# A decoder of two post-norm layers on one core: a 2-byte copy out of PSUM walks one sequence after the other, with a new table of nominal times

## The chip, the cores and the metric

The kernel runs on one core of one Trainium2 chip. The metric is the device time of one execution in microseconds, from three runs. A core has TensorE (PE), which multiplies matrices into PSUM; VectorE (DVE), ScalarE (ACT) and GpSimd (POOL), which work on elements; and SyncE (SP), which here issues DMAs. Each engine takes its own instructions strictly in order, and the engines wait for each other by semaphores.

## The reference

Two decoder layers with a layer norm after each block, over 32 sequences of 64 tokens of 128 features. Layer 0 is a shaped causal attention of 16 heads, a cross attention of 16 heads, and a ternary FFN with a convolution. Layer 1 is a single-head attention with rotary positions, a cross attention of 16 heads, and a block of single-head attention followed by eight dense experts with softmax gates. Cut to the part that the changed copy belongs to:

```python
def _L0_ffn_ref(x, w1, conv_w, conv_b, w2):          # x: 32 x 64 x 128, hidden 512
    def act_quant(x):
        scale = 127.0 / jnp.clip(jnp.max(jnp.abs(x), axis=-1, keepdims=True), 1e-05)
        return jnp.clip(jnp.round(x * scale), -128, 127) / scale
    ...
    h = bit_linear(x, w1)                            # quantised x times ternary w1
    h = depthwise_conv1d(h.transpose(0, 2, 1), conv_w, conv_b)   # 3 taps along the sequence
    h = h.transpose(0, 2, 1)
    h = jax.nn.silu(h)
    return bit_linear(h, w2)                         # h quantised per token, w2 ternary
```

After both layers' attentions, the last block adds the experts' output, weighted by the gates, and the last layer norm gives the result.

## The kernel before

**Tiling.** The 2048 tokens are cut into 8 jobs of 256 tokens (four sequences, two tiles of 128 tokens). Even jobs are stream 0 and odd jobs stream 1. Each stream has its own buffers and its own PSUM banks pS, pT and pG (512 f32 a partition each), so two jobs are in work at a time, one about half a job ahead of the other. A third program is the experts of a finished job: 40 units for eight experts (four blocks of the hidden layer and one broadcast of the gate each), on the banks pZ and pY. A unit is three f16 matmuls (lines 1586 to 1588) or one (line 1600), a ScalarE step out of the bank (`hh` on line 1674, `gB` on 1665), and the f32 matmul down, line 1616, three units later.

**What sets the order.** Each engine's instruction stream is a merge (`in_time`) of generators: the set-up, eight jobs, eight experts' programs. A generator yields the nominal time of the piece that comes next; the piece with the least time is issued, then its generator runs to its next yield. The nominal time of a place in job n is START[n] + STRETCH[n] * (WHEN[place] + NUDGE[n][place] + after). The experts of job n start at the larger of at("end") + EXPERTS_AFTER[n] and the end of the experts before; their units follow in steps of UNIT[n]. The set-up's later pieces are at 20 + (t - 20) * SETUP. The times order the pieces; they start nothing: what an instruction waits for is its semaphores alone.

**The ternary FFN of a job** (places "quantise", "xq", "conv"). VectorE quantises x2 (lines 1409 to 1428), TensorE transposes it (819), ScalarE and VectorE split it into f16 parts (1067, 1238) in an order in which the two sequences of a tile are interleaved, so that a tap of the convolution is a shift by two columns. TensorE does the convolution as ten matmuls for each tile i = 0, 1 (all projections and the rest of `mm` are recorded on line 781). For each tile: ScalarE tanh (1177), VectorE the hidden value, its maximum, the scales and the scaled value (1440, 1443, 1447, 1453, 1454, 1459), ScalarE the conversion to bf16 integers `hqb` (1183), TensorE four bf16 transposes into the first 256 f32 columns of the tile's bank (966, with four small matmuls of the scales ahead), ScalarE the copy of these 512 bf16 a partition into `hqT` (1189, the changed one), TensorE the ternary matmul down into pG (four, on line 781, pG<-w2q,pt), and VectorE the sum into z (1464). `hqb` and `hqT` are one buffer for both tiles, so the second tile's conversion waits for the first's transposes, and its copy for the first's matmul down. Then follow a layer norm (DVE 1317 to 1331, with POOL's power on line 1517) and the transposes of the next block.

In PSUM the tokens of a tile lie interleaved, position 2s + b for token s of sequence b (h is the block of 128 hidden features, NB = 2, S = 64). In `hqT` they lie as b * 64 + s.

Of the kernel before, what the change touches and what calls it, by code (L numbers as in the profile page):

```python
# [8 lines left out]
BF16 = mybir.dt.bfloat16  # L9
# [5 lines left out]
B, S, D = 32, 64, 128  # L15
# [13 lines left out]
NB = P // S  # L29
# [5 lines left out]
HB = HIDDEN // P  # L35
# [32 lines left out]
START = [10.2, 79.825, 146.9, 214.15, 282.55, 350.95, 422.5, 490.075]  # L68
STRETCH = [1.4029, 1.3816, 1.3916, 1.412, 1.4212, 1.4301, 1.3891, 1.3926]
EXPERTS_AFTER = [1.5, -4.0, -4.0, -4.0, 0.9, -2.9, -4.0, 11.3]  # L70
UNIT = [1.391, 1.31, 1.313, 1.103, 1.445, 1.298, 1.229, 0.49]
SETUP = 1.0554
BEGIN = (0.0, 1.4, 3.8, 5.2)
GATES = 5.0
WHEN = {"load": -14.78, "k0": -7.89, "keys": 0.0, "values": 1.34, "spread0": 1.53, "mha0": 4.16, "k2": 14.27,
# [4 lines left out]
NUDGE = {  # L80
# [35 lines left out]
class Job:  # L116
# [12 lines left out]
    def then(self, after, units=0):  # L129

        return self.experts + after + units * UNIT[self.n]

# [350 lines left out]
def step_bank(k, s, i):  # L483

    return (bank_s(k, s), bank_t(k, s))[i % 2]
# [569 lines left out]
def job_scalar(nc, act, k, J):  # L1055

    s = J.s
# [813 lines left out]
```

## Time and profile before

| | |
|---|---|
| median of 3 runs | 764.77 us (761.98 to 766.14) |
| the profiled execution | 763.15 us |
| its span, first to last instruction | 761.4 us |
| busy: TensorE, VectorE, ScalarE, GpSimd | 633.5, 447.0, 408.3, 135.0 us |
| mean granted clock of TensorE | 0.898 of full speed |

All rows are of the one profiled execution. A row of a timeline begins with the start in microseconds from the span's start and the duration; brackets at its end give how long the engine was idle before and who released it. The names after the operation are output<-input. The span starts with some 20 us of loads, the experts of the last job run alone from about 721 us, and between these the two streams and the experts share the engines.

### The profile page before, as it was taken

Reading aid. Unit: us, or ns where it says so; the run is one execution under the profiler, and the core shown is the slowest. Engines: PE = TensorE matmul, PEld = TensorE weight load, DVE = VectorE, ACT = ScalarE, POOL = GpSimd, SP = SyncE. Lnnn points to the kernel's source line nnn. Section 1 sums busy time; section 2 is a strip of 40 time slices with the busy share of each in tenths; the row PEclk is TensorE's granted clock in tenths of the full one; section 3 lists DMA queues with packets and bytes.
Section 4 is the critical chain, followed back from the end, with each engine's and each line's share of the span. In section 5 each row is a group of like instructions: output and inputs, shape, how many; then the busy total and the mean of one; then the engine's idle time right before and its main releaser. Section 6 shows DMA issues by size and latency. Waiting matters only on the chain. (4 is left out here: it accounts for less than half of the span.)

```text
span 761.4 us, 14189 instructions
## 1 busy us (share of the span) xinstructions
PE 633.5 (83%) x5298; PEld 449.6 (59%) x5298; DVE 447.0 (59%) x1237; ACT 408.3 (54%) x842; POOL 135.0 (18%) x193
## 2 busy tenths in 40 slices
PE   4674678679997999789987998699987999689696
PEld 2451456357765676566755776476755776456464
DVE  5565567656666775377646665667556665543311
ACT  3242436456755674566655674465654575455353
POOL 3012132102022111112102202202102201111212
PEclk9656759789999999899998999799997999799888
DMA  6502312200012000110021000110021000000000
GB/s 202 147 1 72 119 51 79 62 30 29 2 35 63 16 15 15 49 35 29 2 63 36 29 2 16 41 43 29 3 62 36 29 2 1 8 1 1 8 0 8
DMA packets 35943, 27.99 MB, mean 37 GB/s; under 512 B 3801, under 2 KB 32481, under 8 KB 35874
## 3 DMA queue, kind: packets, MB, share of 16 engines
q1 hardware_dynamic: 35154, 25.65, 11.3%
q10 hardware_dynamic: 720, 1.44, 0.7%
q8 instruction: 42, 0.69, 0.4%
q14 instruction: 27, 0.22, 0.1%
HBM read 19.73 MB, written 7.34 MB: 36 GB/s over the span
## 5 line engine op out<-in xcount | busy, mean ns | idle before, releaser
L1674 ACT ACTIVATE hh<-pZ,cols 128x256 f32<-128x256 f32 x235 | 112.3, 478 | 104.7 <-PE pZ L1588 103.6
L1616 PE MATMUL pY<-hh,w2e 128*128 128x256 f32 x480 | 153.9, 406 | 1.5 <-DVE ym L1732 1.5
L1769 POOL TENSOR_TENSOR acc<-acc,ym 128x256 f32<-128x256 f32 x64 | 46.9, 733 | 293.7 <-DVE ym L1732 293.7
L1616 PEld LDWEIGHTS pY<-hh,w2e 128*128 128x128 f32 x480 | 76.6, 197 | 12.2 <-issue 2.0
L1586 PE MATMUL pZ<-x6h,w1e 128*128 128x256 f16 x235 | 65.5, 279 | 11.3 <-ACT hh L1674 7.9
L1517 POOL TENSOR_TENSOR rstd<-ve,half 128x2 f32<-128x2 f32 x40 | 28.3, 706 | 254.8 <-DVE ve L1324 254.6
L1115 ACT ACTIVATE pr<-sx 128x512 f32<-128x512 f32 x96 | 60.0, 628 | 20.0 <-DVE sx L1269 19.7
L871 PEld LDWEIGHTS pG<-vb,pt 128*64 128x64 f32 x1536 | 59.2, 148 | 10.1 <-issue 9.2
L1587 PE MATMUL pZ<-x6h,w1e 128*128 128x256 f16 x235 | 64.3, 274 | 0.0
L1588 PE MATMUL pZ<-x6h,w1e 128*128 128x256 f16 x235 | 64.3, 274 | 0.0
L871 PE MATMUL pG<-vb,pt 128*64 128x18 f32 x1536 | 63.0, 218 | 0.0
L1732 DVE TENSOR_TENSOR ym<-pY,gB 128x256 f32<-128x256 f32 x60 | 25.4, 423 | 64.0 <-PE pY L1616 63.9
L1261 DVE TENSOR_REDUCE mx<-pS 128x8 f32<-128x512 f32 x48 | 33.0, 688 | 23.3 <-PE pS L849 23.0
L1331 DVE TENSOR_SCALAR x<-z,mv,rstd 128x128 f32<-128x128 f32 x80 | 37.7, 513 | 15.0 <-POOL rstd L1517 14.8
L1586 PEld LDWEIGHTS pZ<-x6h,w1e 128*128 128x128 f16 x235 | 22.8, 97 | 36.1 <-ACT hh L1674 22.6
L781 PE MATMUL pS<-xT,wp 128*128 128x256 f32 x96 | 32.9, 442 | 7.5 <-DMA cT<-in_cT 5.7
L1665 ACT COPY gB<-pZ 128x256 f32<-128x256 f32 x59 | 22.7, 385 | 28.5 <-PE pZ L1600 27.7
L781 PE MATMUL pG<-w2q,pt 128*128 128x128 bf16 x64 | 8.1, 266 | 34.8 <-ACT pt L1189 34.8
L858 PE MATMUL pS<-consts,pr 128*128 128x128 f32 x192 | 31.4, 289 | 5.2 <-ACT pr L1115 5.2
L858 PE MATMUL pT<-consts,pr 128*128 128x128 f32 x192 | 32.0, 293 | 3.1 <-ACT pr L1115 3.1
L1261 DVE TENSOR_REDUCE mx<-pT 128x8 f32<-128x512 f32 x48 | 32.7, 681 | 3.1 <-PE pT L849 2.9
L1269 DVE TENSOR_TENSOR sx<-pT,mx 128x512 f32<-128x512 f32 x48 | 32.9, 686 | 0.7
(241 smaller groups left out, 1304.6 us busy)
## 6 DMA issues: line engine op xcount, KB each, us to landing
k_scratch<-kh SPq DMA_DIRECT2D x48, 128.0 KB, 1.8
ks<-k_scratch SPq DMA_DIRECT2D x96, 64.0 KB, 2.0
sx<-in_x SPq DMA_DIRECT2D x16, 128.0 KB, 2.8
stage<-in_w1e SPq DMA_DIRECT2D x8, 256.0 KB, 3.6
w2e<-in_w2e SPq DMA_DIRECT2D x8, 256.0 KB, 4.3
xT<-in_xT SPq DMA_DIRECT2D x8, 128.0 KB, 2.3
cT<-in_cT SPq DMA_DIRECT2D x8, 128.0 KB, 2.4
x<-in_x SPq DMA_DIRECT2D x8, 128.0 KB, 2.2
```

The costliest lines, as they stand in the source:

```text
L781: return nc.tensor.matmul(o, a, b, start=start, stop=stop)
L858: last = nc.tensor.transpose(step_bank(k, s, i)[:, p * P:(p + 1) * P], k.pr[:, s, n % 2, p * P:(p + 1) * P], ident)
L871: last = nc.tensor.matmul(G_[S * b:S * b + S, pair * VW:(pair + 1) * VW], k.pt[:, s, n % 2, tok], k.vb[m][:, SEQS * s + NB * t + b, pair, ...
L1115: nc.scalar.activation(k.pr[:, s, n % 2, :], k.sx[:, s, n % 2, :], ACT.Exp, scale=scale_mha).then_inc(k.exps[s], 1)
L1261: V.tensor_reduce(k.mx[:, s, n % 2, :], step_bank(k, s, i).rearrange("p (h s) -> p h s", s=S), AX_X, ALU.max).then_inc(k.shifted[s], 1)
L1331: V.tensor_scalar(dst[:, t, :], k.z[:, t, :], k.mv[:, t, 0:1], k.rstd[:, t:t + 1], ALU.subtract, ALU.mult).then_inc(k.ln_done[s], 1)
L1586: nc.tensor.matmul(o, a[0], b[0], start=start, stop=False)
L1587: nc.tensor.matmul(o, a[0], b[1], start=False, stop=False)
L1588: return nc.tensor.matmul(o, a[1], b[0], start=False, stop=stop)
L1616: nc.tensor.matmul(down_bank(k, J, e), k.w2e[:, cols], k.hh[:, e % 2, j, :], start=(j == 0), stop=(j == EB - 1)).then_inc(k.down_b, 1)
L1674: nc.scalar.activation(k.hh[:, e % 2, j, :], up_bank(k, J, n), ACT.Relu, bias=k.cols[:, B1COL + b:B1COL + b + 1]).then_inc(k.up_read, 1)
L1769: Q.tensor_tensor(k.acc[:], k.acc[:], k.ym[:, e % 2, :], ALU.add).then_inc(k.acc_done, 1)
```

## The change

Two edits. The copy on line 1189 moves the same 512 elements of each partition to the same places, but in another order: before, for each block h and token s the two sequences b in turn; after, for each h and b the 64 tokens of the sequence. So before, it reads densely and writes alternately to two places 64 elements apart; after, it writes densely and reads every second element. And the tables of nominal times have new numbers: START is 2.4 us later for every job, STRETCH[3], EXPERTS_AFTER, UNIT[6], UNIT[7], SETUP, WHEN and NUDGE differ as shown (NUDGE cut to four of its jobs).

```diff
@@ -65,51 +65,53 @@
 COPIES = ["x1", "o1", "x3", "sv0", "sp0", "so0", "x4", "o2", "x5", "sq1", "sk1", "sp1", "so1"]
 
 
-START = [10.2, 79.825, 146.9, 214.15, 282.55, 350.95, 422.5, 490.075]
-STRETCH = [1.4029, 1.3816, 1.3916, 1.412, 1.4212, 1.4301, 1.3891, 1.3926]
-EXPERTS_AFTER = [1.5, -4.0, -4.0, -4.0, 0.9, -2.9, -4.0, 11.3]
-UNIT = [1.391, 1.31, 1.313, 1.103, 1.445, 1.298, 1.229, 0.49]
-SETUP = 1.0554
+START = [12.6, 82.225, 149.3, 216.55, 284.95, 353.35, 424.9, 492.525]
+STRETCH = [1.4029, 1.3816, 1.3916, 1.408, 1.4212, 1.4301, 1.3891, 1.3926]
+EXPERTS_AFTER = [1.5, 7.2, -2.7, 2.3, 0.9, 7.4, 4.2, 3.4]
+UNIT = [1.391, 1.31, 1.313, 1.103, 1.445, 1.298, 1.244, 1.123]
+SETUP = 1.0806
 BEGIN = (0.0, 1.4, 3.8, 5.2)
 GATES = 5.0
-WHEN = {"load": -14.78, "k0": -7.89, "keys": 0.0, "values": 1.34, "spread0": 1.53, "mha0": 4.16, "k2": 14.27,
-        "ln0": 14.62, "x1": 17.2, "spread1": 19.35, "mha1": 21.21, "o1": 31.41, "y1": 32.58, "ln1": 32.34,
-        "quantise": 29.8, "xq": 37.17, "conv": 38.48, "ln2": 49.18, "x3": 51.55, "rope": 53.27, "sha0": 56.74,
-        "ln3": 62.36, "x4": 64.57, "spread2": 67.35, "mha2": 68.79, "o2": 78.99, "y2": 80.23, "ln4": 80.34,
-        "x5": 83.9, "sha1": 86.98, "x6": 95.08, "end": 97.52}
+WHEN = {"load": -16.6, "k0": -8.03, "keys": 0.0, "values": 1.13, "spread0": 1.53, "mha0": 4.16, "k2": 14.13,
+        "ln0": 14.2, "x1": 17.34, "spread1": 19.35, "mha1": 21.21, "o1": 31.27, "y1": 32.93, "ln1": 32.69,
+        "quantise": 29.8, "xq": 37.17, "conv": 38.48, "ln2": 49.18, "x3": 51.69, "rope": 53.27, "sha0": 56.74,
+        "ln3": 62.01, "x4": 64.43, "spread2": 67.35, "mha2": 68.79, "o2": 78.99, "y2": 80.23, "ln4": 80.27,
+        "x5": 83.9, "sha1": 86.98, "x6": 94.94, "end": 97.52}
 NUDGE = {
-    0: {"load": -2.94, "k0": -6.0, "values": 0.26, "spread0": -2.45, "mha0": 1.96, "k2": -3.69, "ln0": -2.94,
-        "x1": 5.79, "spread1": 4.76, "mha1": 0.7, "o1": 6.0, "y1": 1.12, "ln1": -3.2, "quantise": -4.13, "xq": 1.82,
-        "conv": 1.26, "ln2": -0.28, "x3": -0.35, "rope": -0.7, "sha0": -0.28, "ln3": -5.02, "x4": -0.21,
-        "spread2": -0.28, "mha2": -0.21, "o2": -0.28, "y2": 1.61, "ln4": 0.98, "x5": 0.42, "x6": -0.63},
...
-    4: {"load": 6.0, "k0": 0.28, "values": 0.42, "spread0": 0.7, "k2": 0.28, "ln0": -0.98, "x1": 0.21,
-        "spread1": -0.21, "mha1": -0.14, "o1": -0.35, "y1": -0.63, "ln1": -0.7, "quantise": -2.59, "conv": -0.35,
-        "ln2": -0.7, "x3": 0.49, "sha0": 0.7, "ln3": -1.68, "x4": 0.35, "spread2": 0.14, "mha2": -0.21, "o2": 0.7,
-        "y2": 0.21, "ln4": -5.65, "x5": 0.14, "sha1": -0.49, "x6": -0.35},
...
-    5: {"load": -5.65, "k0": 0.84, "values": -0.14, "spread0": -0.14, "k2": -0.14, "ln0": 1.61, "x1": 0.7,
-        "spread1": 0.42, "o1": 1.54, "y1": 1.05, "ln1": -0.42, "quantise": 5.44, "xq": 0.42, "conv": 0.21,
-        "ln2": 0.63, "x3": 0.21, "sha0": -0.07, "x4": 0.49, "spread2": 0.21, "o2": 0.14, "y2": -0.28, "ln4": 0.35,
-        "x5": 0.35, "sha1": 0.21, "x6": -1.33, "end": 2.54},
...
-    6: {"load": 4.2, "k0": 5.04, "values": -0.14, "spread0": 1.19, "k2": -0.49, "ln0": -0.7, "spread1": 0.21,
-        "ln1": 2.1, "quantise": -1.19, "xq": -0.35, "ln2": -0.07, "x3": 1.4, "rope": 0.7, "sha0": 0.49,
-        "ln3": -0.84, "x4": -0.14, "spread2": 0.35, "mha2": 0.14, "o2": 0.28, "ln4": 0.21, "x5": -0.7, "x6": 3.01,
-        "end": 0.91},
...
+    0: {"load": -2.85, "k0": -4.25, "values": -3.59, "spread0": -3.62, "mha0": 4.04, "k2": -1.24, "ln0": -3.9,
+        "x1": 3.83, "spread1": 3.85, "mha1": -0.91, "o1": 6.0, "y1": 6.0, "ln1": 0.65, "quantise": -2.68, "xq": 3.9,
+        "conv": 2.03, "ln2": 0.28, "x3": 0.49, "rope": -0.35, "sha0": -0.28, "ln3": -5.93, "x4": -1.4,
+        "spread2": -0.21, "mha2": -0.21, "y2": 0.49, "ln4": 1.05, "x5": 0.49, "x6": -0.21},
...
+    4: {"load": -1.56, "k0": -0.14, "values": 0.14, "spread0": 0.21, "k2": -0.07, "ln0": -1.26, "x1": 0.35,
+        "spread1": -0.35, "mha1": -0.56, "o1": 0.21, "y1": -0.35, "ln1": -0.49, "quantise": -1.33, "xq": -0.63,
+        "conv": -0.35, "ln2": -1.68, "x3": 0.42, "rope": -0.07, "sha0": 0.7, "ln3": 0.93, "x4": 0.91,
+        "spread2": 0.14, "o2": 0.84, "y2": 1.19, "ln4": 0.09, "x5": 0.07, "sha1": 4.34, "x6": 1.47},
...
+    5: {"load": 1.63, "k0": -0.14, "values": -0.4, "spread0": -0.07, "k2": -0.98, "ln0": 0.7, "x1": 0.07,
+        "spread1": 0.21, "o1": 0.63, "y1": 0.21, "ln1": 0.21, "quantise": -1.49, "conv": 0.98, "ln2": 0.63,
+        "x3": 1.33, "rope": 0.07, "sha0": 0.35, "ln3": -1.1, "x4": 0.7, "spread2": 0.14, "mha2": -0.56, "o2": -0.56,
+        "y2": -0.56, "ln4": 1.49, "x5": 0.7, "sha1": 0.21, "x6": -1.19, "end": -3.06},
...
+    6: {"load": -3.2, "k0": 5.18, "values": 0.28, "spread0": 1.68, "k2": -1.54, "ln0": 0.07, "x1": 0.35,
+        "spread1": 0.91, "mha1": 0.7, "o1": 0.7, "y1": 0.07, "ln1": 0.79, "quantise": 4.13, "xq": 0.49,
+        "conv": 0.21, "ln2": -0.35, "x3": 0.98, "rope": 0.77, "sha0": 0.49, "ln3": -0.49, "x4": -0.21,
+        "spread2": 0.28, "o2": 0.28, "ln4": 0.49, "x5": 0.14, "sha1": 0.14, "x6": 1.54, "end": -2.45},
...
@@ -1186,8 +1188,8 @@
         act.wait_ge(k.h_T[s], J.times(TS, i + 1))
         if i:
             act.wait_ge(k.down_done[s], J.times(TS, i))
-        nc.scalar.copy(k.hqT[s].rearrange("p h (b s) -> p h s b", s=S),
-                       step_bank(k, s, i)[:, 0:256].bitcast(BF16).rearrange("p (h s b) -> p h s b", h=HB, b=NB)).then_inc(k.h_copied[s], 1)
+        nc.scalar.copy(k.hqT[s].rearrange("p h (b s) -> p h b s", s=S),
+                       step_bank(k, s, i)[:, 0:256].bitcast(BF16).rearrange("p (h s b) -> p h b s", h=HB, b=NB)).then_inc(k.h_copied[s], 1)
 
     yield J.at("conv", 1.3)
     tanh(0)
```

## Rows read from the trace of the kernel before

**Rows 1.** The page, part 1: busy us (share of the span) xinstructions.
```profile
PE 633.5 (83%) x5298; PEld 449.6 (59%) x5298; DVE 447.0 (59%) x1237; ACT 408.3 (54%) x842; POOL 135.0 (18%) x193
```

**Rows 2.** What TensorE waited for: us in total, times, longest.
```profile
PE pG L781 <- ACT pt L1189: 34.8, 16, 2.5
PE pG L819 <- DVE x L1331: 15.6, 11, 3.4
```

**Rows 3.** ScalarE's forms: count | busy, mean ns | idle before.
```profile
L1108 ACT COPY pt<-pT 128x512 f32<-128x512 f32 x48 | 28.2, 588 | 7.3 <-PE pT L858 6.6
...
L1189 ACT COPY pt<-pS 128x512 bf16<-128x512 bf16 x8 | 19.6, 2444 | 4.0 <-PE pS L966 3.9
L1189 ACT COPY pt<-pT 128x512 bf16<-128x512 bf16 x8 | 19.5, 2436 | 8.0 <-PE pT L966 8.0
L1095 ACT CAST qs<-pS 128x512 f16<-128x512 f32 x24 | 14.0, 584 | 8.5 <-PE pT L781 8.3
...
L1077 ACT COPY xT<-pG 128x256 f32<-128x256 f32 x32 | 11.9, 371 | 19.5 <-PE pG L819 19.4
...
L1067 ACT CAST xqh<-pG 128x256 f16<-128x256 f32 x8 | 3.7, 459 | 11.5 <-PE pG L819 11.5
```

**Rows 4.** VectorE's forms, the same columns.
```profile
L1292 DVE SCALAR_TENSOR_TENSOR z<-osum,rows,om 128x128 f32<-128x128 f32 x16 | 5.6, 350 | 0.3
L1286 DVE TENSOR_TENSOR om<-pG,rd 128x128 f32<-128x128 f32 x32 | 9.2, 289 | 0.9
```

**Rows 5.** Timeline of TensorE, the first wait below 1.86 us, of seven.
```profile
232.42 0.40 PE L781 MATMUL pG<-w2q,pt 128*128 128x128 bf16 x4 [1.69 <-ACT pt L1189]
```

**Rows 6.** Timeline around the first copy of job 1.
```profile
149.41 2.45 ACT L1189 COPY pt<-pS 128x512 bf16<-128x512 bf16 x1 [0.71 <-PE pS L966]
...
150.46 0.49 DVE L1459 TENSOR_SCALAR pr<-sx,hm 128x512 f32<-128x512 f32 x1
...
151.92 0.61 PE L781 MATMUL pG<-w2q,pt 128*128 128x128 bf16 x4 [2.54 <-ACT pt L1189]
```

**Rows 7.** Timeline around the first copy of job 5.
```profile
484.34 2.45 ACT L1189 COPY pt<-pS 128x512 bf16<-128x512 bf16 x1 [0.83 <-PE pS L966]
...
486.37 0.49 DVE L1459 TENSOR_SCALAR pr<-sx,hm 128x512 f32<-128x512 f32 x1
...
486.84 0.61 PE L781 MATMUL pG<-w2q,pt 128*128 128x128 bf16 x4 [2.54 <-ACT pt L1189]
...
488.37 0.42 DVE L1238 TENSOR_TENSOR x6h<-pG,x6h 128x256 f16<-128x256 f32 x1 [0.53 <-ACT x6h L1067]
...
491.65 0.21 PE L1586 MATMUL pZ<-wg,x6h 128*128 128x8 f16 x1
```

**Rows 8.** Stretches at low clock: us, busy by engine, PEclk, DMA, GB/s; sum.
```profile
149.40:159.60 10.20, 5.16 (x32) 4.01 (x32) 3.45 (x11) 5.67 (x4) 1.01 (x2) 0.50 0.09 26
...
sum 61.60, PE 47.88 PEld 35.09 DVE 27.25 ACT 23.28 POOL 10.99; mean PE 4.79 PEld 3.51 DVE 2.73 ACT 2.33 POOL 1.10
```

**Rows 9.** Timeline, two experts' matmuls at either clock.
```profile
392.19 0.60 PE L1616 MATMUL pY<-hh,w2e 128*128 128x256 f32 x2
...
400.06 1.06 PE L1616 MATMUL pY<-hh,w2e 128*128 128x256 f32 x2
```

**Rows 10.** Start, job 0; the last row is the form's mean over the run.
```profile
52.79 0.62 ACT L608 CAST w1c<-x 128x512 f16<-128x512 f32 x1
...
58.74 0.71 POOL L1517 TENSOR_TENSOR rstd<-ve,half 128x2 f32<-128x2 f32 x1 [8.28 <-DVE ve L1324]
...
59.49 2.27 DVE L1331 TENSOR_SCALAR x<-z,mv,rstd 128x128 f32<-128x128 f32 x2 [0.82 <-POOL rstd L1517]
...
63.98 0.69 PE L819 MATMUL pG<-consts,om 128*128 128x128 f32 x2 [6.72 <-DVE om L1428]
...
65.77 0.60 PE L781 MATMUL pS<-convb,ones 64*128 64x512 f16 x1 [0.24 <-DVE xqh L1238]
...
L1331 DVE TENSOR_SCALAR x<-z,mv,rstd 128x128 f32<-128x128 f32 x80 | 37.7, 513 | 15.0 <-POOL rstd L1517 14.8
```

More of the change, by code:

```diff
@@ L65 @@
 COPIES = ["x1", "o1", "x3", "sv0", "sp0", "so0", "x4", "o2", "x5", "sq1", "sk1", "sp1", "so1"]
-START = [10.2, 79.825, 146.9, 214.15, 282.55, 350.95, 422.5, 490.075]
-STRETCH = [1.4029, 1.3816, 1.3916, 1.412, 1.4212, 1.4301, 1.3891, 1.3926]
-EXPERTS_AFTER = [1.5, -4.0, -4.0, -4.0, 0.9, -2.9, -4.0, 11.3]
-UNIT = [1.391, 1.31, 1.313, 1.103, 1.445, 1.298, 1.229, 0.49]
-SETUP = 1.0554
+START = [12.6, 82.225, 149.3, 216.55, 284.95, 353.35, 424.9, 492.525]
[3 more added lines that the diff above has]
+SETUP = 1.0806
 BEGIN = (0.0, 1.4, 3.8, 5.2)
 GATES = 5.0
-WHEN = {"load": -14.78, "k0": -7.89, "keys": 0.0, "values": 1.34, "spread0": 1.53, "mha0": 4.16, "k2": 14.27,
[4 rows of a table removed]
-NUDGE = {
[27 rows of a table removed]
-        "end": 0.91},
[4 rows of a table removed]
+WHEN = {"load": -16.6, "k0": -8.03, "keys": 0.0, "values": 1.13, "spread0": 1.53, "mha0": 4.16, "k2": 14.13,
[4 rows of a table added]
+NUDGE = {
[8 rows of a table added]
+        "end": -3.85},
[25 rows of a table added]
 }
```

33 rows, old and new, of the table NUDGE are left out of this document.

## The prediction

> **What bounds the kernel now.** I read the page first. TensorE is busy 83% of the span, VectorE 59%, ScalarE 54% [rows 1], so on the whole TensorE's one in-order queue carries the time, and what counts is where that queue stands still. The list of what TensorE waited for answers that: by far its longest entry is the down projection of the ternary FFN waiting for the copy on line 1189, 34.8 us in 16 waits, 2.2 us each [rows 2]. The next entries are under half of it. All that is behind that matmul in the queue (the other stream's attention, the experts' units) stands too, so these waits lie on the path that sets the end.
>
> Then the forms of ScalarE, to see why. A copy of 512 elements a partition out of PSUM takes 588 ns in f32, and 584 ns where the output is 16-bit and dense; the copy on line 1189, 512 elements too, takes 2436 to 2444 ns, over four times as much [rows 3]. It differs in two ways: its source is bf16, read in order, and it writes 2-byte elements alternately to two places 64 elements (128 bytes) apart.
>
> Last the timeline around single copies, for what else would be late once it is short, and the granted clock there.
>
> **The copy.** The new form writes 2-byte elements in order and reads bf16 with a step of two (4 bytes). No row has that reading. From below the price is 0.58 us: the dense 16-bit write on line 1095 [rows 3]. From above it is 2.44 us, if it is the bf16 source that costs. Between them: a 16-bit write with a step of 4 bytes (line 1067) takes 459 ns where the f32 copy of 256 takes 371 [rows 3], so a small step costs 88 ns in 256 elements, 0.18 us in 512, which would make 0.76. And VectorE's read of PSUM in runs of 8 elements with gaps (line 1286) takes 289 ns, no more than its dense one on line 1292 (350 ns, an operation with more operands) [rows 4]; gaps in a read of PSUM show no price there. I take 0.58, the saving 2.44 - 0.58 = 1.86 us for each of 16 copies. On the Trainium skill's page "SBUF — State Buffer" (section "Door 1: The DMA port swizzle", the note on cachelines) SBUF has lines of 16 bytes and each access that crosses to another one is penalised, and PSUM has lines of 8 bytes. By that rule the old walk changes its line at every write and the new one at every eighth, and the trace agrees that the walk over lines is dear (2.44 us against 0.58); the same note lets the new walk find only two elements in each PSUM line, which speaks for the dear-read rival below.
>
> **What of it reaches the path.** A wait can't shrink by more than it is. Seven of the 16 are below 1.86: 1.69, 1.77, 1.77, 1.56, 1.84, 1.62 and 1.76, together 12.0 (the first of them in [rows 5], the others are alike). The other nine are 34.8 - 12.0 = 22.8, 2.53 each, and shrink by 9 x 1.86 = 16.7. Together 28.7 us.
>
> Each job has two such copies, and behind the first stands the second tile's chain: VectorE's last step (line 1459), ScalarE's conversion (line 1183), the transposes. In job 1 VectorE ends at 150.46 + 0.49 = 150.95, the old copy at 149.41 + 2.45 = 151.86, the new one would at 149.99: the conversion then starts at 150.95, and 0.91 of 1.86 is had [rows 6]. In job 5 VectorE ends at 486.86 and the old copy at 486.79: nothing is had, the wait for the copy becomes one for VectorE [rows 7]. In job 0 VectorE is done before the short copy would be; in the five others operations of the experts stand between on ScalarE and TensorE and cover what VectorE still lacks, so I leave those six whole. 28.7 - 0.95 - 1.86 = 25.9 us. Behind the second copy come the next job's matmuls, whose inputs have mostly landed.
>
> **What is given back.** TensorE that arrives earlier meets other engines that don't. Loads, POOL's 0.71 us steps of the layer norm [rows 10] and VectorE's chains keep their length. I can't read this off; of the 16 waits two are caught at once by the nearest chain (above), and for those further off I take a fifth of 25.9, 5.2 us, between nothing and the 11.4 that all first copies bring (25.9 less the 14.5 of the second ones: six of 1.86, 1.56 and 1.76).
>
> **The clock.** After the start, between 140 and 715 us, the granted clock falls to 0.50 ten times, for 61.6 us in all, each time at or just behind these copies of a job, where TensorE had stood for 1.5 to 2.5 us twice; in them it was busy 47.9 us [rows 8]. Two f32 matmuls of an expert take 0.60 us at full clock and 1.06 at half [rows 9]. Were all these stretches gone, 47.9 x (1 - 0.60/1.06) = 20.8 us would be had. With the waits cut from 2.5 to 0.7 some of them should shorten, but TensorE also waits for the layer norm and the quantising there. I take a quarter, 5 us, between 0 and 20.8. The rule of the skill's page "TensorE: Matmul & The Clock Gate" (section "HAM oscillation — how this bites in real kernels"), that idle gaps of TensorE bring the clock down, agrees with where the ten stretches lie; it enters no sum.
>
> **The new nominal times.** START moves by 2.4 us for all jobs alike and EXPERTS_AFTER leaves the starts of the experts where they were relative to that (the maximum with the job before decides them), so only pieces that pass each other count. I worked out the nominal time of each piece from the old and the new tables. Most that pass are neighbours and touch nothing they wait for; SP's order changes in three places of the set-up only, POOL's in some twenty. In the last job UNIT goes from 0.49 to 1.123, but its experts run alone and one program's pieces don't reorder: nothing. Two places are worth a price.
> - Start, job 0: POOL's rstd of ln1 stood (52.3) before the three low parts of the taps (52.7 and later), and it waits for VectorE till 58.74; after, it is nominal 60.6, behind the last of them (60.0). Their last input is ready at 52.79 + 0.62 = 53.4 [rows 10], so they run in POOL's idle 8.28 us and nothing waits for them. Before, they ran beside VectorE's line 1331, which then took 2.27 us for two where its mean is 0.51 each, while TensorE stood 6.72 us for the end of that chain [rows 10]. Without them it saves 2.27 - 1.03 = 1.2 us, which I take, between 0 and that. The low parts' own loss of cover costs nothing: the convolution that reads them begins at 65.77 [rows 10].
> - Job 4's second single-head attention moves by 6.9 us, from before job 5's integer transposes to around them (nominal 405.5 to 414.7, transposes at 412.9 and 416.4). Its matmuls then fill the wait of [rows 7] (a gain, up to 1.86), but x6 and so the gate of job 4's experts come later (a loss; if nothing covered the chain, its max, subtraction, exp, sum, four copies and matmuls are some 5 us). In the old run the gate's matmuls came at 491.65 and x6h was ready at 488.37 + 0.42 = 488.79 [rows 7], so 2.9 us of that is slack. I take 0, between -1.9 and +2.5.
> All other exchanges: 0, between -4 and +4.
>
> **Sum.** Span 761.4 - 25.9 + 5.2 - 5 - 1.2 = 734.5. The profiled execution took 763.15, 1.75 outside its span, and the median of the runs is 764.77, 1.6 above it: 734.5 + 1.75 + 1.6 = 737.9, say **738 us**.
>
> **Rivals.**
> - *Given back to the chains of VectorE* (0.10). As in job 5, the short copy is only a wait for line 1459's tile: all the first copies' 11.4 us goes, and the clock with it stays. For it: VectorE is busy 27.3 of the 61.6 us at the low clock [rows 8]; against: in seven jobs it was done before the old copy ended. 764.8 - 14.5 - 1.2 + 2.9 (a fifth) = 752 us.
> - *The copy is only half cheaper* (0.08): the stepped read of PSUM costs, and it takes 1.5 us. 0.94 x 16 = 15, less a fifth 12, with 1.2 of the start: 752 us.
> - *The walk isn't what made it dear* (0.07): bf16 out of PSUM is slow at any order, the copy stays at 2.44, and the exchanges alone act: 764 us, between 760 and 768. For it: no other row reads bf16 from PSUM. Against: a 4-byte step alone already showed on line 1067. The skill's page "ScalarE: Activation LUTs" (section "Step-by-step: what each stage is for") has one element per cycle and lane whatever the dtype; the trace's f32 and 16-bit copies agree with it (0.58), line 1189 (2.44) doesn't.
> - *The stepped read is dearer than the scattered write was* (0.05), the one on the other side: place, the 16 copies; each 0.1 us above 2.44 costs 1.6 us, so it decides from 2.44 + 3.8/16 = 2.68 us. At 3.0 it gives 764.8 + 9 - 1.2 = 773 us. Only line 1286, on another engine, speaks against it.
> - *As forecast*: 0.70, itself 724 to 750: low when the clock is had back whole (-16 and 738 is 722), high when the stepped read costs 1.2 us.
>
> **How the numbers follow.** 0.5% (3.8 us) is about what a measurement of this kernel can tell from no change. Forecast, the first two rivals and a little of the third are faster: 0.90; the rest of the third, 0.05, is the same; the last, 0.05, slower. The range of 8 in 10 leaves out the last two rivals (0.12) and some 0.08 of the tails: 721 to 756. The likeliest time is 738.
>
> **What would show it.** Right: line 1189 at 0.6 us (0.58 to 0.8); TensorE's wait for it under 8 us in all; ScalarE's busy time down by some 30 us, TensorE's idle time by 25; fewer or shorter stretches at clock 0.50; the mean clock above 0.90; line 1331 at its first place near 1 us for two. Wrong: line 1189 above 1.5 us; or new waits of the transposes on line 966 for line 1183, or of line 1183 for 1459, in more than two jobs; or the experts' gate of job 4 waiting for x6.

## The result and the profile after

The changed kernel takes **716.88 us** (716.52 to 721.3, 4 runs) against 765.45 us (761.98 to 766.84) for the kernel before on the same chip: ratio 0.9385, interval [0.9336, 0.9434]. That is 48.6 us less, where 27 were forecast; it lies 4 us below the range. In two of the experiments (731.4 and 710.9 us below) the profiled run was 7 and 10 us above the median; its rows aren't used but for one stretch that is named there.

The page's part 1 of the changed kernel, for [rows 1] (span 714.9 us, mean granted clock 0.929):

```profile
PE 618.3 (86%) x5298; PEld 437.6 (61%) x5298; DVE 443.2 (62%) x1237; ACT 379.6 (53%) x842; POOL 134.6 (19%) x193
```

Split the 46.5 us that the span lost by what TensorE did. Its *busy* time fell by 633.5 - 618.3 = 15.2, although it has the same 5298 matmuls. That is put down to the clock; the last section sets busy time beside low clock for six runs. Its *idle* time fell from 127.9 to 96.6, by 31.3. ScalarE's busy time fell by 28.7, nearly the 16 x 1.86 of the copies.

What TensorE waited for, for [rows 2] (us in total, times, longest):

```profile
PE pG L821 <- DVE x L1333: 13.9, 9, 3.4
...
PE pG L783 <- ACT pt L1191: 5.4, 10, 0.7
...
PE pS L783 <- ACT pt L1185: 4.6, 5, 1.5
```

The wait for the copy went from 34.8 to 5.4. Lines are two further down than before. The forms say why, for [rows 3] and, last, [rows 10] (count | busy, mean ns | idle before):

```profile
L1191 ACT COPY pt<-pT 128x512 bf16<-128x512 bf16 x8 | 4.7, 585 | 4.4 <-PE pT L968 4.4
...
L1191 ACT COPY pt<-pS 128x512 bf16<-128x512 bf16 x8 | 4.7, 583 | 2.7 <-PE pS L968 2.5
...
L1333 DVE TENSOR_SCALAR x<-z,mv,rstd 128x128 f32<-128x128 f32 x80 | 34.1, 468 | 14.3 <-POOL rstd L1519 14.2
```

Job 1's first copy, for [rows 6]. The copy takes 0.58 us, TensorE waits 0.68 where it waited 2.54, and then, as forecast, it waits for the second tile's conversion (line 1185), because VectorE's line 1461 ended at 144.69:

```profile
143.21 0.58 ACT L1191 COPY pt<-pS 128x512 bf16<-128x512 bf16 x1 [0.76 <-PE pS L968]
...
143.85 0.61 PE L783 MATMUL pG<-w2q,pt 128*128 128x128 bf16 x4 [0.68 <-ACT pt L1191]
144.20 0.49 DVE L1461 TENSOR_SCALAR pr<-sx,hm 128x512 f32<-128x512 f32 x1
...
144.72 0.72 ACT L1185 ACTIVATE pt<-pr,scal 128x512 bf16<-128x512 f32 x1 [0.93 <-DVE pr L1461]
...
145.50 0.38 PE L783 MATMUL pT<-hm,consts 128*64 128x1 f32 x4 [0.61 <-ACT pt L1185]
```

Job 5, for [rows 7]. Job 4's attention has moved in between the two tiles (the matmuls with `oT` and `kh` on line 783 come right behind the down projection), and TensorE doesn't wait for the second tile's conversion. The gate's matmuls, which had 2.9 us of slack, now wait 0.34 us for `x6h`:

```profile
453.62 0.57 ACT L1191 COPY pt<-pS 128x512 bf16<-128x512 bf16 x1
...
454.24 0.40 PE L783 MATMUL pG<-w2q,pt 128*128 128x128 bf16 x4
454.67 0.71 PE L783 MATMUL pG<-oT,kh 128*128 128x128 f32 x4
...
459.16 0.18 PE L1588 MATMUL pZ<-wg,x6h 128*128 128x8 f16 x1 [0.34 <-DVE x6h L1240]
```

The stretches after 140 us at granted clock 0.50 (1.2 of 2.4 GHz), for [rows 8]; same columns, then the sum (another one begins 1.9 us before the end):

```profile
142.90:153.20 10.30, 8.34 (x73) 6.51 (x71) 6.05 (x26) 3.81 (x9) 1.97 (x3) 0.50 0.15 43
614.00:620.80 6.80, 5.89 (x22) 4.40 (x22) 4.12 (x17) 1.21 (x4) 1.63 (x3) 0.50 0.07 19
672.00:682.20 10.20, 6.02 (x26) 3.21 (x26) 3.57 (x15) 2.75 (x8) 1.62 (x3) 0.50 0.05 14
sum 27.30, PE 20.24 PEld 14.12 DVE 13.74 ACT 7.77 POOL 5.22; mean PE 6.75 PEld 4.71 DVE 4.58 ACT 2.59 POOL 1.74
```

The last of them lies behind the last job's gate. Before, the stretch there came after 715 us, and so it wasn't among the ten of 61.6 us:

```profile
719.40:729.70 10.30, 7.64 (x25) 4.38 (x26) 2.57 (x10) 3.27 (x9) 0.46 (x1) 0.50 0.05 14
```

So eleven of 71.9 us have become three of 27.3, and of the forecast's ten two of 17.1 us are left; between 153 and 614 us there is none.

Job 0's start, for [rows 10]: line 1333's two take 0.60 us instead of 2.27, and TensorE waits 4.65 instead of 6.72:

```profile
58.25 0.71 POOL L1519 TENSOR_TENSOR rstd<-ve,half 128x2 f32<-128x2 f32 x1 [2.99 <-DVE ve L1326]
58.99 0.60 DVE L1333 TENSOR_SCALAR x<-z,mv,rstd 128x128 f32<-128x128 f32 x2 [0.82 <-POOL rstd L1519]
...
61.41 0.69 PE L821 MATMUL pG<-consts,om 128*128 128x128 f32 x2 [4.65 <-DVE om L1430]
```

### The profile page after: what moved, and what is told of

It is laid out like the page before. It is cut to its first block and busy times, and to the rows that moved or that the text cites. A ratio compares the mean times of both kernels' runs of the same rounds, so it can differ in the third digit from the quotient of the medians.

```text
span 714.9 us, 14189 instructions
## 1 busy us (share of the span) xinstructions
PE 618.3 (86%) x5298; PEld 437.6 (61%) x5298; DVE 443.2 (62%) x1237; ACT 379.6 (53%) x842; POOL 134.6 (19%) x193
## 5 line engine op out<-in xcount | busy, mean ns | idle before, releaser
L1618 PE MATMUL pY<-hh,w2e 128*128 128x256 f32 x480 | 148.8, 395 | 0.2 <-DVE ym L1734 0.2
L1618 PEld LDWEIGHTS pY<-hh,w2e 128*128 128x128 f32 x480 | 74.1, 191 | 11.0 <-issue 2.8
L1117 ACT ACTIVATE pr<-sx 128x512 f32<-128x512 f32 x96 | 60.4, 630 | 23.5 <-DVE sx L1271 23.2
L1333 DVE TENSOR_SCALAR x<-z,mv,rstd 128x128 f32<-128x128 f32 x80 | 34.1, 468 | 14.3 <-POOL rstd L1519 14.2
L1271 DVE TENSOR_TENSOR sx<-pS,mx 128x512 f32<-128x512 f32 x48 | 32.8, 685 | 0.8
```

What stands on the lines that cost most here:

```text
L1117: nc.scalar.activation(k.pr[:, s, n % 2, :], k.sx[:, s, n % 2, :], ACT.Exp, scale=scale_mha).then_inc(k.exps[s], 1)
L1271: V.tensor_tensor(k.sx[:, s, n % 2, :].rearrange("p (h s) -> p h s", s=S), step_bank(k, s, i).rearrange("p (h s) -> p h s", s=S), k.mx[:, ...
L1618: nc.tensor.matmul(down_bank(k, J, e), k.w2e[:, cols], k.hh[:, e % 2, j, :], start=(j == 0), stop=(j == EB - 1)).then_inc(k.down_b, 1)
```

## The experiments

Times are medians; in brackets is the median of the kernel before in the same comparison. "Low clock" is the sum of the stretches at 0.50 from 140 us to the last job's gate, the gate's own included: 71.9 us before, 27.3 in the changed kernel.

### The two edits apart

The kernel before with only the new walk (lines as before):

```diff
-        nc.scalar.copy(k.hqT[s].rearrange("p h (b s) -> p h s b", s=S), ...
+        nc.scalar.copy(k.hqT[s].rearrange("p h (b s) -> p h b s", s=S), ...
```

> The kernel before with the new walk of the copy alone, all nominal times as they were. The changed kernel gained 48 us where 27 were forecast. Theory A (waits and clock): the 34.8 us of waits for the copy come back whole and the clock falls far less often behind them, and the tables are worth at most 5 us: this kernel takes 718 to 726 us. Theory B (tables): the copy is worth what was forecast, some 26 us, and the surplus is from the new order: 736 to 744 us. Both: the copy takes 0.58 us.

Measured: **723.7 us** [767.8], ratio 0.9443 [0.9391, 0.9495]. Its page and its list of waits:

```profile
PE 617.8 (86%) x5298; PEld 438.4 (61%) x5298; DVE 445.7 (62%) x1237; ACT 379.6 (53%) x842; POOL 134.8 (19%) x193
```

```profile
PE pG L819 <- DVE x L1331: 15.0, 11, 3.4
...
PE pG L819 <- DVE om L1428: 7.0, 2, 6.7
PE pS L781 <- ACT pt L1183: 6.8, 5, 2.3
PE pG L781 <- ACT pt L1189: 6.3, 10, 0.7
...
PE pT L781 <- ACT pt L1183: 3.8, 5, 1.8
```

This run carries most of the explanation. Of its span (722.5, 38.9 less) 34.8 - 6.3 = 28.5 us are the waits cut, against 28.7 forecast. The only new entry of any size is the last, the second tile's conversion: 3.8 us in five jobs, where I had foreseen 2.8 in two. The other large waits stand as they were (15.0 against 15.6, 7.0 and 7.0, 6.8 and 6.8): nothing was given back to them. Of the small ones the one for VectorE's `qh` on line 1248 grew most, from 2.1 to 3.9. And TensorE's busy time fell by 15.7 us; low clock 27.3.

The new tables with the old walk:

```diff
-        nc.scalar.copy(k.hqT[s].rearrange("p h (b s) -> p h b s", s=S), ...
+        nc.scalar.copy(k.hqT[s].rearrange("p h (b s) -> p h s b", s=S), ...
```

> The changed kernel with the old walk: only the tables of nominal times are new. Theory A: within 5 us of the kernel before, 760 to 768 us. Theory B: 743 to 750 us, 16 to 20 us below the kernel before, since the new order is worth that much with either copy.

Measured: **754.0 us** [767.8], 0.9828 [0.9778, 0.9877]: the tables alone are worth 14 us (9.7 by the profiled spans), not nothing. Its page and its wait for the copy:

```profile
PE 631.9 (84%) x5298; PEld 448.8 (60%) x5298; DVE 444.3 (59%) x1237; ACT 407.3 (54%) x842; POOL 134.4 (18%) x193
```

```profile
PE pG L783 <- ACT pt L1191: 33.8, 16, 2.5
```

The wait is nearly as long as before, the low clock 64.8 us, and TensorE's busy time only 1.6 lower: 8.1 of the 9.7 us are idle time of TensorE elsewhere. By medians the two edits are worth 44 and 14 us singly and 49 together, so they overlap.

Beside the new walk the tables' gain is small against the noise: 723.7 to 716.9 is 7 us by the medians and 7.6 by the profiled spans, but 4.4 by the two ratios (0.9443 and 0.9385 of 765), whose intervals overlap. The single runs don't (716.5 to 721.3 against 723.0 to 725.2).

### The clock by itself

The kernel before, old walk and old order, with idle matmuls ahead of each down projection in jobs 1 to 7, so that TensorE works through the wait (for the second tile it first waits for z, which it would wait for anyway):

```diff
+        if i:
+            pe.wait_ge(k.z_done[s], J.times(8, 1 + i))
+        if J.n:
+            for _ in range(14):
+                mm(G_[:, ST:2 * ST], k.ones[:], ..., True, True)
```

> The kernel before, with 14 matmuls of 256 columns that nobody reads put ahead of TensorE's wait for the copy, in jobs 1 to 7 (at full clock some 1.5 us of work inside a wait of 1.6 to 2.5). The walk, the copy's 2.44 us and the order stay. It tells the clock's part from the wait's. If the low clock behind the copies comes from TensorE's standing there and is worth 10 us or more: the stretches at 0.50 between 140 and 660 us go from 62 us to under 25, and the time falls to 748 to 758 us. If the clock is worth the 5 us of the forecast or less: 760 to 770 us, whatever the clock does.

Measured: **750.6 us** [767.8], 0.9789 [0.9741, 0.9837]; low clock 20.5 us. The page's part 1, and one wait for the copy with what TensorE does meanwhile:

```profile
PE 638.4 (85%) x5494; PEld 456.0 (61%) x5494; DVE 446.3 (60%) x1237; ACT 407.7 (54%) x842; POOL 134.8 (18%) x193
```

```profile
231.59 1.69 PE L781 MATMUL pG<-ones 128*128 128x256 f16 x14
234.30 0.40 PE L781 MATMUL pG<-w2q,pt 128*128 128x128 bf16 x4 [1.02 <-ACT pt L1194]
```

The down projection still starts when the copy of 2.45 us ends; nothing that computes comes earlier but through the clock. So the clock is worth 17 us by the medians (12.4 by the profiled spans, 761.4 to 749.0). The 196 idle matmuls take 23.7 us, so TensorE's own work takes 614.7 against 633.5: of 18.8 us that the clock gave, 12.4 reached the span and a third was waited away elsewhere. The forecast's ceiling of 20.8 was sound, the quarter of it was not.

### What of the walk is dear

One run in which each of the 16 places has another form of the copy (most of them leave the tokens in another order, so only their time counts):

```diff
+        forms = {(0, 0): new, (0, 1): (dd, ss),              # dd, ss: dense
+                 (1, 0): (dd.rearrange("p (s b) -> p b s", b=2), ss.rearrange("p (b s) -> p b s", b=2)),
+                 (2, 0): alt(2), (2, 1): alt(4), (3, 0): alt(8), (3, 1): alt(16), (4, 0): alt(32), (4, 1): old,
+                 ...                                         # alt(d): two places d elements apart in turn
+                 (6, 0): write step 8, (6, 1): read step 8, (7, 0): old walk in f32, (7, 1): dense f32}
```

> The copy in another walk for each tile of each job, for its price alone; all but the first form and the old one leave the deinterleaving out or put the elements elsewhere, so the output isn't the reference's. Jobs and tiles: 0.0 the new walk; 0.1 dense to dense; 1.0 dense read, writes with a step of 4 bytes; 1.1 step of 4 bytes in both; 2.0, 2.1, 3.0, 3.1, 4.0 dense read, writes alternating between two places 2, 4, 8, 16, 32 elements apart; 4.1 the old walk (64 apart); 5.0 read and write both alternating 64 apart; 5.1 four places 32 apart; 6.0 writes with a step of 16 bytes; 6.1 dense writes, reads with a step of 16 bytes; 7.0 the old walk over 256 f32 words; 7.1 256 f32 words dense. If it is the jump of a 2-byte write that costs: 0.58 us for all dense writes, 2.4 us for writes alternating 16 elements apart and more, less where both places share a line, and 7.0 is near 0.4 or at most twice that. If it is the number of changes of line at any width, 7.0 costs half of the old walk, 1.2 us. If the stepped read costs anything, 6.1 shows it above 0.6.

Its timeline, in this order: write step of 2 elements (4 bytes); two places 2 elements apart, 4 apart (8 bytes), 8 apart (16 bytes), 16 apart; the old walk; write step 8 elements with a dense read; read step 8 with a dense write; the old walk and a dense copy on 256 f32.

```profile
145.28 0.74 ACT L1212 COPY pt<-pS 128x512 bf16<-128x512 bf16 x1 [0.71 <-PE pS L966]
...
223.21 0.58 ACT L1212 COPY pt<-pS 128x512 bf16<-128x512 bf16 x1 [0.38 <-PE pS L966]
...
225.97 0.58 ACT L1212 COPY pt<-pT 128x512 bf16<-128x512 bf16 x1 [0.58 <-PE pT L966]
...
299.41 2.43 ACT L1212 COPY pt<-pS 128x512 bf16<-128x512 bf16 x1 [0.71 <-PE pS L966]
...
305.69 2.44 ACT L1212 COPY pt<-pT 128x512 bf16<-128x512 bf16 x1 [1.28 <-PE pT L966]
...
390.91 2.44 ACT L1212 COPY pt<-pT 128x512 bf16<-128x512 bf16 x1 [1.28 <-PE pT L966]
...
554.14 2.43 ACT L1212 COPY pt<-pS 128x512 bf16<-128x512 bf16 x1 [0.25 <-PE pS L966]
...
560.56 0.59 ACT L1212 COPY pt<-pT 128x512 bf16<-128x512 bf16 x1 [0.86 <-PE pT L966]
...
632.79 0.61 ACT L1212 COPY pt<-pS 128x256 f32<-128x256 f32 x1
...
636.29 0.37 ACT L1212 COPY pt<-pT 128x256 f32<-128x256 f32 x1 [0.71 <-PE pT L966]
```

The price is all in the write: a stepped read with a dense write takes 0.59, a dense read with a stepped write 2.43. What counts isn't how far apart the two places are, but whether the next write leaves the 16 bytes of the last: alternating 8 bytes apart is free, 16 bytes apart costs the whole 1.86 us, and further apart nothing more. A plain write step of 4 bytes costs 0.16. This agrees with the rule cited from the Trainium skill's page "SBUF — State Buffer" (section "Door 1: The DMA port swizzle", the note on cachelines): a 2-byte write that stays in the 16 bytes of the one before is cheap, and one that leaves them is dear. The lines of 8 bytes that the same note gives PSUM showed no price on ScalarE's reads. The old walk in f32 leaves the 16 bytes at every write too and costs 0.24 us for 256 elements, far less for each than the 2-byte one.

### How much of the copy counts

Half of the blocks with the old walk, half with the new:

```diff
+        nc.scalar.copy(hqT[:, 0:2] "p h (b s) -> p h s b", bf[:, 0:256] "p (h s b) -> p h s b")
+        nc.scalar.copy(hqT[:, 2:4] "p h (b s) -> p h b s", bf[:, 256:512] "p (h s b) -> p h b s")
```

> The changed kernel with half of the copied blocks in the old walk and half in the new, as two copies of 256: some 1.7 us in place of 0.58 or 2.44. If the time followed the waits alone: 16 x 1.1 = 18 us more, 735 us. If the clock's part comes in full as soon as TensorE stands for more than a microsecond or so: 745 to 750 us. If the clock comes in later than that: 733 to 738 us, with under 30 us at 0.50 between 130 and 660 us.

Measured: **734.5 us** [765.5], 0.9604 [0.9558, 0.965]. The two halves overlap and end 1.52 us after the first began, midway between 0.58 and 2.44:

```profile
224.25 1.30 ACT L1192 COPY pt<-pS 128x256 bf16<-128x256 bf16 x1 [0.35 <-PE pS L968]
225.05 0.72 ACT L1194 COPY pt<-pS 128x256 bf16<-128x256 bf16 x1
```

The wait is 19.1 in 16, TensorE's busy time 623.4, the low clock 41.0: all between the changed kernel's (5.4, 618.3, 27.3) and those of the old walk on the new tables (33.8, 631.9, 64.8). Between these three lengths no threshold shows: each us taken off the 16 copies took 1.2 to 1.3 off the span (751.7, 732.3, 714.9) and 0.9 to 1.0 off the waits.

The new walk five times over, four of them into a spare tile, so that ScalarE is as long at it but writes densely:

```diff
+        for again in range(4):
+            nc.scalar.copy(k.spare[:, again]..., bf)
```

> The changed kernel with four more copies of the same tile ahead of the real one, all in the new walk, into a spare buffer that nobody reads: together as long as the old copy, some 2.4 us, but no scattered write anywhere. If only the length of ScalarE's work counts: as the new tables with the old walk, 751 to 757 us. If the scattered writes also slowed others through SBUF: clearly below that, 735 to 745 us.

Measured: **759.1 us** (750.5 to 760.1) [765.5], 0.9892 [0.9827, 0.9958]. The profiled run is the fastest of the four, 750.5. In it the five take 2.54 us, the wait is 34.5 in 16 and the low clock 64.8, much as with the old walk on the new tables (33.8 and 64.8, 754.0 us). So the scattered writes hurt by their length; no run shows that they disturb anybody else.

### Where the tables' gain lies

Forecast were 1.2 us, from the start. The last two columns are profiled times between first copies of jobs.

| walk, tables | us | from job 1's to job 4's | from job 4's to job 6's |
|---|---|---|---|
| old, old (before) | 765 | 245.7 | 170.5 |
| old, new | 754.0 | 242.1 | 169.8 |
| new, old | 723.7 | 231.7 | 162.7 |
| new, new (the change) | 716.9 | 231.6 | 156.2 |

Beside the new walk most of the gain is between jobs 4 and 6 (6.5 us), and 2.1 us come before job 1's first copy; beside the old one it is elsewhere (4.5 us before job 1's, 3.6 to job 4's, 0.7 to job 6's). Six mixtures were run to pin it to a row; all use the new walk.

Rows 4 and 5 of NUDGE old, the rest new:

```diff
-    4: {... "sha1": 4.34, "x6": 1.47},    5: {... "x6": -1.19, "end": -3.06},
+    4: {... "sha1": -0.49, "x6": -0.35},  5: {... "x6": -1.33, "end": 2.54},
```

> The changed kernel with the NUDGE rows of jobs 4 and 5 as they were before. With the new walk the tables are worth 7 us (723.7 against 716.9), and between the profiles 4.4 of these come between the second copies of job 4 and of job 5. If it is the move of job 4's second single-head attention around job 5's transposes: 721 to 725 us. If the gain lies elsewhere or is spread thin: 715 to 719 us.

**741.7 us** [765.5], 0.9685 [0.9638, 0.9733]. The old "end" beside the new EXPERTS_AFTER[5] starts job 5's experts some 5 us late, so it was repeated with the new "end":

> As e5_jobs45_old, but with the new number for the place end in both rows, so that the experts of jobs 4 and 5 start where the new table puts them; in e5 the old one stood beside the new EXPERTS_AFTER and put job 5's experts 5 us later. If the move of job 4's second single-head attention around job 5's transposes carries most of the tables' 7 us: 720 to 724 us, with a stretch at 0.50 near the copies of job 5. If not: 715 to 719 us. If e5's 25 us had nothing to do with the experts' start: 735 us or more.

**731.4 us** (729.5 to 738.8) [767.1], 0.9566 [0.9496, 0.9636]: rows 4 and 5 back to old cost 14.5 us, twice what taking back the whole tables costs.

The kernel of the new walk with job 5's clock repaired by idle matmuls instead (nine ahead of the integers' transposes, four ahead of the down projection, in job 5 alone):

```diff
+        if J.n == 5:
+            for _ in range(n):
+                mm(G_[:, ST:2 * ST], k.ones[:], ..., True, True)
     def hidden_T(i):
+        if J.n == 5 and i:
+            pe.wait_ge(k.z_done[s], J.times(8, 1 + i))
+        fill(9)
```

> e1_copy_only (old tables, new walk, 723.7 us) with idle matmuls in job 5 alone, ahead of TensorE's waits for the integers (9 each) and for the copies (4 each). In e1 TensorE stands there 1.6 and 1.8 us for line 1183, as VectorE is late, and a stretch of 10 us at 0.50 follows. If that stretch is what the tables' move in job 4 avoids, it goes here too and the time falls by 2 to 4 us, to 719 to 722 us. If the tables' gain is the filled waits themselves: 723 to 725 us.

**725.5 us** [767.1], 0.9461 [0.9395, 0.9527]: the stretch there shrank from 10.3 to 3.4 us and nothing was had against the new walk's 723.7 (161.8 us from job 4 to 6, 162.7 without). What the tables bring in job 5 isn't that stretch.

The new walk on old tables with job 4's two moved places alone:

```diff
-         ... "sha1": -0.49, "x6": -0.35},
+         ... "sha1": 4.34, "x6": 1.47},
```

> The kernel before with the new walk, and of the new tables only the two moved places of job 4 (sha1's number from -0.49 to 4.34, x6's from -0.35 to 1.47). The new walk on the old tables gave 723.7 us, the changed kernel 716.9. If the move of job 4's sha1 past the exchange carries the tables' gain: 717 to 720 us, with the 10.2 us stretch at the lower clock in job 5 gone. If it is one of many small parts: 722 to 725. If it only fits with the rows around it, as mixed rows did in the two runs on jobs 4 and 5: 726 or more.

**728.7 us** [765.1], 0.9499 [0.9443, 0.9554]; 162.2 us from job 4 to 6: it isn't that one move. TensorE's wait for the second tile's conversion in job 5 shrank only from 1.78 to 0.96 us. And with the start alone (START, SETUP, row 0 new):

> The kernel before with the new walk, and of the new tables only the start (START, SETUP and job 0's numbers). The changed kernel reaches job 0's last marker about 3.9 us ahead of the new walk on old tables, job 1's about 2.1 us ahead. If the start carries that and the rest keeps it: 720 to 722 us. If what is gained at the start is lost again before job 1's experts (the prediction's 1.2 us at most): 722.5 to 724.

**729.6 us** [765.1], 0.9532 [0.9478, 0.9587]. Job 1's first copy comes 2.4 us earlier than on the old tables (142.9 against 145.3), and all of that and more is lost by job 7's (617.4 against 615.4). The marker at job 1 is itself uncertain by some 2 us: three profiles with the new walk and the old start, of kernels that differ only in jobs 4 and 5, have it at 143.9, 145.3 and 147.2. The reverse, everything new but the start:

> The changed kernel with the old START, SETUP and job 0's numbers. Measured from job 1's first copy of the integers to job 7's, the profiles have 463.8 us in the changed kernel, 470.2 in the new walk on old tables, 474.5 with the start alone new: what the tables bring seems to lie there and not in the start. If so: some 464 us between these copies and 716 to 719 us in all. If every mixed table is worse than a whole one, as in the runs so far: over 470 us between them and 724 to 730.

**725.8 us** [766.3], 0.9485 [0.9444, 0.9526]; 157.1 us from job 4 to 6. The gain in the middle is there without the new start, but with the old start job 1's first copy comes 5.2 us later (148.4 against 143.2), which is near the 147.2 of one of those three. Last, WHEN and rows 4 and 5 new, with the start of job 5's experts, on the old tables:

> The new walk on the old tables, with WHEN, the rows of jobs 4 and 5 and the start of job 5's experts new. Between the first copies of job 4 and of job 6 the changed kernel takes 156.2 us, the new walk on old tables 162.8. If these rows carry the gain by themselves: under 158 us there and 717 to 720 in all. If they only fit beside the other rows: 162 or more there and 723 to 730.

**744.6 us** [766.3], 0.9717 [0.967, 0.9764]; 161.9 us from job 4 to 6, but 245.0 from job 1 to 4. So none of the six reached even the old tables' 723.7 us. Three (725.8, 728.7, 729.6) have intervals that touch its own; the others (731.4 by a hair, 741.7, 744.6) are slower beyond them. Four (731.4, 741.7, 729.6, 744.6) lie outside every case that I had written down ahead. Neither job 4's move, nor the start, nor rows 4 and 5 carry the gain by themselves. Between jobs 4 and 6 the rows 4 and 5 are needed and aren't enough: 156.2 us with everything new, 165.5 and 166.1 in the two kernels with the old ones (the second from the high profile, whose loss lies before job 1's first copy, at 150.9), and 161.9 with the new ones on the old tables. Which rows together do it stays open.

### Keeping the clock at the start

The changed kernel with idle matmuls in jobs 0 and 1, in waits for VectorE (14 ahead of x1, 16 and 4 ahead of xq, 4 ahead of the integers, 3 ahead of the down projection):

```diff
+    def fill(n):
+        if J.n == 0:
+            pe.wait_ge(k.set_pool, 12)
+        if J.n < 2:
+            for _ in range(n):
+                mm(k.pY[:, 0:ST], k.ones[:], ..., True, True)
```

> The changed kernel with idle matmuls (into pY, which nobody reads till the first experts) ahead of TensorE's waits in jobs 0 and 1: 14 before the transposes of x1, 16 and 4 before those of xq, 4 before the integers' and 3 before each matmul down. The changed kernel runs some 85 us at half clock in its first 155 us. If the fills hold the clock up there as they did behind the copies, 3 to 8 us fewer: 709 to 714 us. If that stretch is bound by the chain through VectorE, ScalarE and the loads: 716 to 720 us even where the clock is higher.

**712.7 us** (709.9 to 714.6) [765.5], 0.9307 [0.9265, 0.935]; the interval just overlaps the changed kernel's. Job 1's first copy comes at 137.3 instead of 143.2. With 8 and 22 more in the last job's gates:

```diff
+        if tail(J):
+            nc.tensor.matmul(bank_g(k, g)[:, ST:2 * ST], k.ones[:], ...)     # n times
```

> e8_fill_start (712.7 us) with 8 and 22 more idle matmuls in the last job's gate, where TensorE waits 1.4 and 2.8 us and then runs the last experts' first 10 us at 0.50 although it is busy throughout. If these keep the clock: 3 to 5 us fewer than e8, 708 to 710 us. If the stretch comes anyway: 712 to 714 us.

**710.9 us** (707.3 to 721.3) [767.1], 0.9265 [0.9201, 0.9329]. Its spread left it open, so it ran again:

> The kernel of e11 once more: the changed kernel with idle matmuls in jobs 0 and 1 and in the last job's gate. With the tail's stretch at the lower clock gone it should be 1 to 2 us under the version without the tail's fills (712.7 us): 710.5 to 712. If the tail's clock costs nothing, since other engines set the end: 712 to 714.

**709.5 us** (707.1 to 710.3) [765.1], 0.9257 [0.921, 0.9303]. This is the fastest version, 7 us below the changed kernel. The last 52 us without the tail's matmuls and with them:

```profile
655.00:707.00 52.00, 40.29 (x225) 27.08 (x223) 12.23 (x39) 22.19 (x53) 9.80 (x15) 0.90 0.02 5
```

```profile
655.00:707.00 52.00, 42.91 (x270) 30.40 (x268) 12.67 (x40) 23.61 (x57) 10.31 (x16) 0.99 0.02 6
```

The granted clock is 0.99 instead of 0.90, and from job 7's first copy to the end it takes 105.7 instead of 108.6 us. The intervals of the two ratios overlap; with both runs of this version and the profile, some 3 us are likely.

## Why the prediction missed

The copy's price and the path it lies on were right; the clock and the tables were far too small in the sum, and what is given back too large. With the walk alone the kernel takes 723.7 us, inside the range of 721 to 756; the tables took it past. By profiled spans, forecast 26.9 us, measured 46.5:

- **The copy: right.** 0.58 us forecast, 0.58 measured; the write was what is dear, the stepped read free.
- **What reaches the path: right.** 28.7 forecast, 28.5 had in the run of the walk alone. Behind it I foresaw 2.8 us of new waits for line 1183 in jobs 1 and 5; it was 3.8 in five jobs. In the two jobs that I had named it is 1.07 and 1.78, against 0.95 and 1.86; in three more it is 0.22 to 0.47, and in the last three there is none, which fits the cover by the experts that I argued. With the 0.2 above it is a miss of 1.2.
- **What is given back: too much, 5.2 forecast, 1.5 found.** TensorE's idle time fell by 127.9 - 104.7 = 23.2 with the walk alone, where 28.5 - 3.8 = 24.7 would be all. The larger waits of the list kept their size. That each stream's chain starts at a matmul of TensorE, and so comes earlier with it, would explain this; no run tries it. The fifth had no row behind it. The run with idle matmuls shows that some of what the clock gives is given back too (18.8 us of TensorE's work, 12.4 of the span), for which the forecast had no term.
- **The clock: wrong, and the largest miss. 5 forecast, TensorE's busy time fell by 15.7** with the walk alone, and the run with idle matmuls gives 12 to 17 for the clock by itself. The sum for all ten stretches (20.8, or 0.34 us for each us) was the right price per stretch; I gave it a quarter because TensorE waits elsewhere too. With the walk alone 41.1 of the 61.6 us went, two thirds, which is 13.9 us at that price; the rest came from the stretches before 140 us (78.5 became 71.7) and behind the last job's gate (14.7 became 9.4), which the forecast had left out. But the forecast had read itself that each stretch lay at or behind these copies where TensorE had stood for 1.5 to 2.5 us twice, and with such waits at 0.7 only three of the ten places stayed: in job 1, in job 5 (where TensorE then waited 1.63 and 1.78 us for line 1183), and in job 7. Where the stretches all lie behind one kind of wait, cutting it should have been given most of them.
- **The tables: wrong, 1.2 forecast, 7.6 in the span** (722.5 - 714.9), 4.4 by the ratios. The mechanism at the start was seen (0.60 for 2.27 us on line 1333, TensorE's wait 2.1 shorter), and job 1's copy came 2.1 us earlier; the rest is between jobs 4 and 6. There the move of job 4's attention did what was described: the new wait for the conversion (1.78 us with the old tables) is gone and the gate waits only 0.34. By itself the move gained nothing, so the step that failed was to price the other exchanges one pair at a time, at "0, between -4 and +4": between jobs 4 and 6 the new rows of jobs 4 and 5 gain only beside other new ones. Why stays open. And EXPERTS_AFTER doesn't leave all starts where they were: job 7's experts come 2.3 us earlier against its START, which I had overlooked; no run has this alone.

In numbers: idle time 23.2 instead of 25.9 - 5.2 = 20.7 gives 2.5 us, the clock 15.7 - 5 = 10.7, the tables 7.6 - 1.2 = 6.4: together 19.6, the whole of 46.5 - 26.9. This split follows single profiled runs, and the tables' part is the least certain.

Of what was named as showing it wrong, two signs came, both small: TensorE's wait for the conversion (line 1183 before, 1185 after) behind the first copy is in five jobs instead of two (0.25 to 0.84 us in the changed kernel), and the gate of job 4's experts waits 0.34 us for `x6h`. Of the rivals, "given back to VectorE", "half cheaper", "not the walk" and "dearer read" are each refuted by the runs. The likeliest one's own range (724 to 750) had the clock whole at its low end, where the walk alone came out (723.7); the tables went past it.

## What to carry to other kernels

A copy with 2-byte output should write runs that fill 16 bytes and leave the stepping to the read side. When TensorE's low-clock stretches all lie behind one wait, price that wait at its length and most of the stretches, look at the whole span for them, and see whether idle matmuls in the waits that remain are worth their slots. A table of nominal times is to be judged whole: parts of the better one beside parts of the other were no faster than the other, and up to 21 us slower.

## What the runs showed of the hardware

- ScalarE writing 512 2-byte elements a partition: 0.58 us if successive elements stay within 16 bytes (also alternating 8 bytes apart), 0.74 with a step of 4 bytes, 2.43 to 2.45 from 16 bytes on, however far. That is 1.86 / 512 = 3.6 ns an element. With f32 the same walk costs 0.61 against 0.37 for 256, under 1 ns an element: the price falls on 2-byte writes.
- ScalarE reading bf16 from PSUM with a step of 4 or 16 bytes costs nothing (0.58, 0.59).
- TensorE's busy time for the same 5298 matmuls, beside all time at the low clock in the span (the span times twice what the mean granted clock lacks to 1): 633.5 us with 155 (before), 631.9 with 141 (tables alone), 624.5 with 127 (five copies), 623.4 with 114 (half), 617.8 with 102 (walk alone), 618.3 with 101 (changed). From the first to the last that is 0.28 us for each us, with single runs off the line by some 2 us.
- Idle matmuls of 256 columns (1.69 us for 14) in a wait keep the clock up: worth 17 us in the kernel before, and 4 (start) and 7 us (start and end) in the changed one. In job 5 of the new walk they kept the clock too and brought nothing.
